# A macaron block's tiles through a longer pipeline: seven steps of feed-forward, paired heads in row halves, layer-norm on ScalarE

### What does this kernel compute?

```
def fp4_quant_dequant(x):                      # blocks of 16 along the last dim
    scale = max(max(|block|) / 6, 1e-12)
    return GRID[nearest(|x| / scale)] * sign(x) * scale      # GRID: 0 .5 1 1.5 2 3 4 6
def fp4_linear(x, w): return quant(x) @ quant(w).T
def ffn(x):           return fp4_linear(silu(fp4_linear(x, w_gate)) * fp4_linear(x, w_up), w_down)   # 256 -> 704 -> 256
def attn(x):          # 16 heads of 16, causal softmax(q k / 4) v over 512 rows, then @ W_o
x = x + 0.5 * ffn(layernorm(x))
x = x + attn(layernorm(x))
x = x + 0.5 * ffn(layernorm(x))
```

### Which lines change?

A tile's feed-forward goes through nine stages at fixed lags of 0 to 6 steps (A, Z, B, T/C, P/D, R, E) in place of four at lags of 0 to 3; the second feed-forward of an element comes one round of eight steps later. Buffers of z, its scales and h's are doubled or more, the residual is kept four elements deep and is no longer copied. A pair of heads lies in rows 0 to 63 and 64 to 127 of the operands, and each head's product reads its own half of the rows. Scores go in three rounds of both heads in two banks, in place of five units in one bank each. The mask of a diagonal block is two matmuls of 64 rows. A maximum covers both heads. The layer-norms' final scale and shift are done by ScalarE, with two more small operations on GpSimd. The steps' lists are rewritten in plain order of stages; the powers of two of h's scale and two multiplications by constants are folded away.

```diff
+S1_ROUNDS = [[(3, 0)], [(0, 0), (2, 128)], [(1, 0)]]
+S2_ROUNDS = [[(0, 0)], [(1, 0), (3, 384)], [(2, 0)]]
+    LAGS = {"A": 0, "Z": 1, "B": 2, "T": 3, "C": 3, "P": 4, "D": 4, "R": 5, "E": 6}
-        which, b, t = (0, i + 1, j) if j < 4 else (1, i - 1, j - 4)
+        which, b, t = (0, i + 1, j) if j < 4 else (1, i - 2, j - 4)
...
-                for a, i, at in S1_UNITS[u]:
-                    hd = 2 * q + a
+                pe.wait_ge(s1_max, (st.n("S1") * ROUNDS + u).value)
+                for i, at in S1_ROUNDS[u]:
                     keys = (i + 1) * P
-                    pe.matmul(bank[:, at:at + keys], q_rows[0:66, hd, i * P:(i + 1) * P], k_rows[0:66, hd, 0:keys], start=True, stop=False)
-                    last = pe.matmul(bank[:, at + i * P:at + keys], ident_bf[:, :], mask_q[:, :], start=False, stop=True)
+                    for a in range(2):
+                        rows = slice(64 * a, 64 * a + K1)
+                        pe.matmul(s1[:, a, at:at + keys], q_rows[rows, p, i * P:(i + 1) * P], k_rows[rows, p, 0:keys], start=True, stop=False)
+                    for a in range(2):
+                        rows = slice(64 * a, 64 * a + 64)
+                        pe.matmul(s1[:, a, at + i * P:at + keys], ident_half[rows, 0, :], mask_q[rows, :], start=False, stop=False)
+                    for a in range(2):
+                        rows = slice(64 * a, 64 * a + 64)
+                        last = pe.matmul(s1[:, a, at + i * P + 64:at + keys], ident_half[rows, 1, :], mask_q[rows, 0:64], start=False, stop=True)
                 last.then_inc(s1_full, 1)
...
+            def s2_round(st, u):
+                pe.wait_ge(exp_done, (st.n("S2") * ROUNDS + u).value)
...
             def step(st):            # PE, after
+                turn_h(st)
+                turn_hz(st)
+                project(st)
+                values(st)
+                turn_o(st)
+                by_key(st, 0)
+                by_query(st, 0)
+                down(st)
+                by_key(st, 1)
+                by_query(st, 1)
+                vee(st, 0)
+                vee(st, 1)
+                by_key(st, 2)
+                by_query(st, 2)
+                turn_m(st)
+                qk(st, 0, 0)
+                qk(st, 0, 1)
+                qk(st, 1, 0)
+                qk(st, 1, 1)
+                turn_go(st)
+                gate(st, 0)
+                up(st, 0)
+                gate(st, 1)
+                up(st, 1)
...
             def step(st):            # ACT, after
+                silu_unit(st, 0)
+                silu_unit(st, 1)
+                turned_h(st)
+                turned_hz(st)
+                exps(st, 0)
+                o_out(st)
+                exps(st, 1)
+                vee(st, 0)
+                vee(st, 1)
+                exps(st, 2)
+                z_shifted(st)
+                a_shifted(st)
+                z_size(st)
+                h_size(st)
+                m_high(st)
+                qk_high(st, 0, 0)
+                qk_high(st, 0, 1)
+                qk_high(st, 1, 0)
+                qk_high(st, 1, 1)
+                go_high(st)
...
-                    chain_of_a.add(dve.tensor_scalar(z[:, :], src, mean_var[:, 0, 0:1], rstd[:, 0, 1:2], ALU.subtract, ALU.mult))
+                    act.activation(z[:, n % 2, :], source(st, "A"), ACT.Identity, bias=rstd[:, n % 2, 2:3], scale=rstd[:, n % 2, 1:2]).then_inc(z_done, 1)
...
-                for a, i, at in S1_UNITS[u]:
-                    last = dve.tensor_reduce(s_max[:, n % 2, TILES * a + i:TILES * a + i + 1],
-                                             (s1_bank, u_bank)[u % 2][:, at:at + (i + 1) * P], X_AXIS, ALU.max)
+                    for i, at in S1_ROUNDS[u]:
+                        last = dve.tensor_reduce(s_max[:, n % 2, :].rearrange("p (a i) -> p a i", i=TILES)[:, :, i],
+                                                 s1[:, :, at:at + (i + 1) * P], X_AXIS, ALU.max)
```

More of the change, by code:

```diff
@@ L89, in __init__, with count @@
         self.number = {}
         so_far = {}
+        def count(group, name, s):
+            self.number[group, name, s] = so_far.get(group, 0)
+            so_far[group] = so_far.get(group, 0) + 1
         for s in range(self.first, self.last):
             for name in self.stages(s):
[L93 to L96, removed]
+                count(name, name, s)
@@ L98, in ffn @@
+        for s in range(self.first, self.last):
+            for name, late in self.ORDER:
+                if name in self.stages(s - late):
+                    for group in self.groups(name):
+                        count(group, name, s - late)
+                    self.number["before", name, s - late] = so_far.get(("all", self.RIVALS.get(name)), 0)
+                    count(("all", name), name, s - late)
     def ffn(self, s):
         i, j = s // 8, s % 8
-        which, b, t = (0, i + 1, j) if j < 4 else (1, i - 1, j - 4)
@@ new lines, in ffn, with tile, at @@
+        which, b, t = (0, i + 1, j) if j < 4 else (1, i - 2, j - 4)
+        return (which, b, t) if 0 <= b < self.NB else None
+    def tile(self, name, s):
+        return self.ffn(s - self.LAGS[name])
+    def at(self, name, s):
+        first, count, stride = self.TIMES[name]
+        b, d = (s - first) // 8 + 1, (s - first) % 8
+        return (b, d // stride) if 0 <= b < self.NB and d % stride == 0 and d // stride < count else None
+    def stages(self, s):
+        own = {name for name in self.LAGS if self.tile(name, s)} | {name for name in self.TIMES if self.at(name, s)}
+        if "E" in own:
+            own.add("E1")
+        if own & {"E", "T"}:
+            own.add("ET")
+        if own & {"G", "OPT"}:
+            own.add("GO")
+        if "C" in own:
+            own.add("U")
+        return sorted(own)
@@ L179, in n, with back, tile, at @@
             return Count(v)
-        slope = self.plan.number[group, name, self.s + 16] - v
-        if self.s + 32 < 8 * (self.plan.NB - 2):
-            assert self.plan.number[group, name, self.s + 32] == v + 2 * slope
+        period = self.plan.PERIOD
+        slope = self.plan.number[group, name, self.s + period] - v
+        if (group, name, self.s + 2 * period) in self.plan.number and self.s + 2 * period < 8 * (self.plan.NB - 1):
+            assert self.plan.number[group, name, self.s + 2 * period] == v + 2 * slope
         return Count(v, slope, self.turn)
[L185 to L199, removed]
+    def back(self, steps):
+        return Step(self.plan, self.s - steps, self.turn)
     def number(self, group, name=None):
         return self.plan.number[group, name or group, self.s]
+    def tile(self, name):
+        return self.plan.tile(name, self.s)
+    def at(self, name):
+        return self.plan.at(name, self.s)
     def batch(self, b):
-        return b if self.turn is None else self.turn * 2 + b
+        return b if self.turn is None else self.turn * (self.plan.PERIOD // 8) + b
 def macaron_kernel(nc, x, wq, wk, wv, wo, wgate, wup, wdown, out):
@@ L308, in macaron_kernel @@
         eps, neg_half = cst[:, 0:1], cst[:, 1:2]
-        gate_undo, h_floor, y_undo, score_mul, o_undo = (cst[:, c:c + 1] for c in range(2, 7))
+        gate_undo, h_floor, up_mul, score_mul, o_undo = (cst[:, c:c + 1] for c in range(2, 7))
         spare = cst[:, 8:9]
@@ L361, in by_block, with source @@
             return ap.rearrange("p (b o) -> p b o", o=BLOCK)
+        def source(st, name):
+            which, b, t = st.tile(name)
+            return x_in[:, t, :] if which == 0 else x_res[:, b % 4, t, :]
         w_tiles = [(m, min(P, F - r), r) for m in (0, 1) for r in range(0, F, P)]
@@ L413, in settle, with send @@
                 sp.wait_ge(made, 12)
[L415 removed]
+            def send(st, half, a):
                 name = "QK"[a] + str(half)
[L422 to L426, removed]
[L427 to L431 removed]
@@ L433, in step, with spread @@
-            def step(st):
-                stack(st, 0, 1)
-                stack(st, 1, 0)
+                if st.has(name):
+                    sp.wait_ge(mix_free, (st.n("mix", name) + 1).value)
+                    settle()
+                    sp.dma_start(bounce[a, half], (q_parts, k_parts)[a][:, :, :]).then_inc(bounced[a][half], 16)
+            def spread(st, half, a):
+                name = "QK"[a] + str(half)
+                if st.has(name):
+                    sp.wait_ge(bounced[a][half], ((st.n(name) + 1) * 16).value)
+                    settle()
+                    for r, part in enumerate(((0, 0, 1), (0, 1, 0))[a]):
+                        for c in range(2):
+                            at = 64 * c + DH * r
+                            sp.dma_start((q_rows, k_rows)[a][at:at + DH, 4 * half:4 * half + 4, :],
+                                         bounce[a, half].rearrange("(h c d) l t -> l c d h t", c=2, d=DH)[part, c]).then_inc(stacked[a][half], 16)
@@ new lines, in rows @@
+            def rows(st):
+                if st.has("M"):
+                    b, p = st.at("M")
```

(225 more changed lines are left out.)

829 lines of the change are left out of this document (325 added, 504 removed), and 3 rows, old and new, of the table TIMES.

### Where does the old version spend its time?

The page is one execution under the profiler, slowest core; times in us unless marked ns, Lnnn a source line. Parts: engine busy times, 40 slices in busy tenths (PEclk is TensorE's granted clock), DMA queues, the critical chain, the costliest instruction groups (busy, mean ns, idle before and its releaser), DMA issues.

```text
span 4327.2 us, 99674 instructions
## 1 busy us (share of the span) xinstructions
PE 3723.6 (86%) x30756; PEld 2360.9 (55%) x30756; DVE 3614.5 (84%) x10322; ACT 2843.9 (66%) x4652; POOL 1930.9 (45%) x2326
## 2 busy tenths in 40 slices
PE   1688988989889898888999898898989989889886
PEld 0345555555555555555555555555555555555553
DVE  6668888888888888888888888888888888888875
ACT  2356666766667666666767676676666777676663
POOL 2324444444444444444444444444444444444423
PEclk9789999999999999999999999999999999999997
DMA  1111111111111111111111111111111111111110
GB/s 35 30 31 32 31 33 40 39 39 25 40 24 39 40 39 32 31 31 34 39 39 39 26 39 24 40 39 39 26 37 25 39 39 40 33 32 34 24 37 9
DMA packets 140813, 145.43 MB, mean 34 GB/s; under 512 B 22880, under 2 KB 123616, under 8 KB 140256
## 3 DMA queue, kind: packets, MB, share of 16 engines
q1 hardware_dynamic: 140256, 138.55, 14.5%
HBM read 87.10 MB, written 50.33 MB: 32 GB/s over the span
## 4 chain that ended last, share of the span: by engine, by line
PE 62%; DVE 12%; issue 11%; ACT 9%; POOL 4%; DMA 1%; DVEq 1%; ACTq 0%; SPq 0%; POOLq 0%
PE mix L675 12%; PE pv_bank L658 7%; PE mix L539 7%; PE g_bank L539 5%; PE s_bank L539 4%; PE s_bank L559 4%; PE s_bank L577 4%; PE trb L594 3%; PE tra L594 2%; PE g_bank L577 2%; PE u_bank L559 2%; PE u_bank L539 2%; ACT hT L789 2%; DVE s_max L997 2%; PE s_bank L578 1%
## 5 line engine op out<-in xcount | busy, mean ns | idle before, releaser
L997 DVE TENSOR_REDUCE s_max<-s_bank 128x1 f32<-128x256 f32 (+3 forms) x1280 | 559.2, 470 | 103.8 <-PE s_bank L560 98.6
L675 PE MATMUL mix<-wd_p,hT 128*128 128x256 f16 (+1 forms) x4608 | 633.3, 279 | 6.4 <-ACT hT L789 3.4
L483 POOL TENSOR_TENSOR rstd<-mean_var,cst 128x1 f32<-128x1 f32 x384 | 146.7, 382 | 1033.6 <-DVE mean_var L1099 887.6
L784 ACT ACTIVATE probs<-s_bank,cst 128x512 f32<-128x512 f32 x768 | 533.4, 695 | 102.3 <-PE s_bank L578 99.7
L675 PEld LDWEIGHTS mix<-wd_p,hT 128*128 128x128 f16 (+1 forms) x4608 | 415.3, 99 | 146.4 <-issue 60.4
L997 DVE TENSOR_REDUCE s_max<-u_bank 128x1 f32<-128x128 f32 (+2 forms) x768 | 368.6, 508 | 147.1 <-PE u_bank L560 146.6
L502 POOL TENSOR_TENSOR h_scaled<-h,h_rec 128x704 f32<-128x704 f32 x256 | 354.7, 1386 | 272.5 <-DVE h_rec L1062 271.8
L559 PE MATMUL s_bank<-k_rows,q_rows 66*128 66x256 f16 (+3 forms) x1280 | 349.2, 314 | 127.7 <-DVE h L1011 69.6
L490 POOL TENSOR_TENSOR h_parts<-h_q,h_mul_hi 128x704 f16<-128x704 f16 x256 | 364.1, 1422 | 203.6 <-DVE h_mul_lo L1130 203.6
L490 POOL TENSOR_TENSOR z_parts<-z_q,z_mul_hi 128x256 f16<-128x256 f16 x256 | 157.5, 615 | 576.1 <-DVE z_mul_lo L1047 576.1
L658 PE MATMUL pv_bank<-probs,v_aug 128*32 128x512 f32 (+3 forms) x4096 | 386.1, 449 | 32.2 <-issue 32.2
(11 more groups left out here) (199 smaller groups left out, 9995.6 us busy)
## 6 DMA issues: line engine op xcount, KB each, us to landing
q_rows<-bounce SPq DMA_DIRECT2D x256, 128.0 KB, 3.7
k_rows<-bounce SPq DMA_DIRECT2D x256, 128.0 KB, 3.7
x_in<-in_L_attn_x_dram SPq DMA_DIRECT2D x128, 128.0 KB, 2.0
bounce<-q_parts SPq DMA_DIRECT2D x64, 256.0 KB, 2.1
bounce<-k_parts SPq DMA_DIRECT2D x64, 256.0 KB, 2.1
out_dram<-y_out SPq DMA_DIRECT2D x128, 128.0 KB, 2.3
q_rows<-m_hi SPq DMA_DIRECT2D x256, 2.0 KB
q_rows<-m_lo SPq DMA_DIRECT2D x256, 2.0 KB
```

The source lines that it names most:

```text
L675: last = pe.matmul(mix[:, 0:D], hT[0:f_rows[c], n % 2, c, a, :], wd_p[0:f_rows[c], c, b, :], start=(c == 0 and p == 0), stop=(c == KF - 1 ...
L784: act.activation(probs[:, q % 4, u, :], (s2_bank, g_bank)[u % 2][:, :], ACT.Exp, scale=score_mul).then_inc(exp_done, 1)
L997: last = dve.tensor_reduce(s_max[:, n % 2, TILES * a + i:TILES * a + i + 1], (s1_bank, u_bank)[u % 2][:, at:at + (i + 1) * P], X_AXIS, ALU ...
```

### What were the times without the change?

| | before |
|---|---|
| time, median of 3 runs | 4326.0 us (4324.99 to 4326.27) |
| span of the profiled execution | 4327.2 us |
| PE busy | 3723.6 us (86%), 30756 matmuls |
| DVE busy | 3614.5 us (84%), 10322 instructions |
| ACT busy | 2843.9 us (66%), 4652 instructions |
| POOL busy | 1930.9 us (45%), 2326 instructions |
| chain that ended last, by engine | PE 62%, DVE 12%, issue 11%, ACT 9%, POOL 4% |
| HBM | read 87.10 MB, written 50.33 MB, 32 GB/s |

### What happened to the run time?

The kernel now needs 19.2% more time.

The changed kernel takes 5156.4 us (median of 4, 5146.89 to 5161.02) against 4326.1 us before (4324.99 to 4328.47): a ratio of 1.1918, 95% interval 1.1901 to 1.1935. The forecast was 3885 us.

A forecast was written before the change was run, and what follows sets the result against it. PE and DVE were taken as neck and neck; a step of PE work plus bank waits, less fillers, falls from 15.8 to 13.9 us. Over 256 steps that gains 490 us, less 50 for the ends: 3885 us, range 3640 to 4160.

The forecast's parts named there:

- PE's wait for DVE's half of the turned rows: PE's wait for DVE's second half of the turned rows, over half its 1.5 us idle a step; deeper pipeline ends it.
- Pairs in row halves: On PE, a pair's heads may run side by side; score and mask columns fall from over 7,000 to some 4,100 a step.
- PE's work: PE's busy time per step, said to fall by 1.3 us from 14.3 to 13.0 through paired scores and masks.
- Work on DVE: DVE's busy time per step, said to fall from 13.8 to about 11 us.
- the terms named for it: DVE's savings: normalisations 0.40 us, and 1.46 in half the steps; small scale operations some 0.9; maxima perhaps 0.4.
- The maxima: On DVE, eight maxima a step become four twice as long, saving perhaps 0.4 us.
- The waits of the score rounds: Each round fills both banks, so PE waits: 0.9 us for an exponential, 0.3 to 0.5 more at the gate.
- the wait on the exponential: PE's third score round waits for an exponential of 1,024 elements, an estimated 0.9 us idle.
- the wait ahead of the gate and up projections: PE's further idle time at the gate, put at 0.3 to 0.5 us.
- fillers: Fillers were to hide part of PE's waits, bringing a step from some 14.3 to 13.9 us.
- the ends: At the run's ends, 12 more, mostly light, steps were to cost an estimated 50 us.
- The way named for a slower end: Unpaired heads, masks costing 0.4 us, every round waiting: 16.6 us a step, some 4,580 us; slower by over 0.2% at 0.05.

### Why was the prediction wrong?

The forecast was 3885 us, 10% faster; the kernel took 5156 us, 19% slower.

**The main cause.** The order of work within a step closed a ring through four in-order engines that is longer than the work of any of them. The mean and variance of the layer-norms stand behind the third maximum in VectorE's list; GpSimd waits for them in the middle of its list, and has h's scaling as its last entry; ScalarE waits for the root and for h_scaled before it goes on to the next step's silu, on which the next scores and maxima hang. ScalarE waited for GpSimd's results 689 us (497.9 + 144.5 + 46.6) of 3,000, 4.4 us of a step of 19.1. In the kernel before it was 245 us, 1.3 us of a step of 16.0, and GpSimd scaled h ahead of both roots. With h's scaling moved up in GpSimd's list and ScalarE's normalisations taken one step later, and nothing else changed, the kernel took 4148.9 us: 1007 us less, and 4% under the kernel before. Each of the two moves alone gave 357 and 66 us.

**The step that failed** is that the deeper pipeline ends PE's wait for DVE's half of the turned rows and brings no such wait of its own, and with it the sum that took a step as PE's busy time plus the waits of its own banks. It counted lags and buffers: a result is used a step or more later, so nobody need wait. But an engine here takes its list in order, and the wait for a result that is not urgent holds up everything behind it. PE was idle for 4.9 us of a step, where the sum had 0.9. The forecast weighed the work of each engine and not the order of the new lists, and that order was there to read in the change. The particular wait for the turned rows did shrink, from 156 to 49 us of 3,000; a wait of 264 us for the turned maxima took its place.

**Pairs in row halves: right.** The two products of 512 columns of a pair, which share no rows, took 0.39 us together, and the masks behind them began 0.21 us after the pair did. Six products of 512 columns over all rows took 1.46 us in the same step, about 0.21 us for each further one, so a pair in sequence would have held the masks back by an estimated 0.43 us. The Trainium skill, page "TensorE: Matmul & The Clock Gate", section "Measured speedup vs the span model", counts a packed group as one matmul and some 4 ns for each further one; the trace agrees in kind, with 0.39 us for the pair. PE's work was forecast at 13.0 us a step; with the ring opened it was 12.9. In the kernel after it was 14.2, since the ring's idle stretches lowered the granted clock from 0.95 to 0.89 (0.96 with the ring opened), and a down projection right behind such a stretch took 3.5 us for its first 16 matmuls, against 2.0 us at full clock with the ring opened.

**Work on DVE: the saving was sized by durations that overlap.** DVE was forecast to lose 2.8 us a step, from 13.8 to about 11, though the terms named for it add up to 2.4. The durations of all its lines, added up over 3,000 us, fell by 2.7 us a step, from 16.0 to 13.2; but its busy time, the union, fell only from 13.8 to 12.2. Before, 2.1 us of a step were operations that ran over one another, after it was 1.0. The maxima gave 0.4 us (3.6 to 3.2), as forecast. ScalarE was forecast near 11 and took 11.4. Neither engine's work entered the sum of the forecast.

**The waits of the score rounds: the size.** With the ring opened PE was idle 2.6 us of a step of 15.5 (501 of 3,000 us), where the forecast had left 0.9 (13.9 less 13.0). Its own terms were sized well: 0.9 us for the wait on the exponential measured 0.8, and 0.3 to 0.5 us for the wait ahead of the gate and up projections measured 0.3 (55.1 us). What it put at nothing were the scores by query waiting for the maxima (64.4 us, 0.3 a step) and the bank of the projections (103.6 us, 0.5 a step), and some 0.6 us a step went to the transfers of operands and to pauses behind which the profile shows no releaser. The 0.4 us that "fillers" were to hide of the waits did not come off. So even without the ring a step is 15.5 and not 13.9 us, which over 256 steps is worth some 400 us. The forecast's own sum had left 327 us for the ends (3885 less 256 times 13.9), since it went from 4326 and a step before of 15.8 us, which over 3,000 us is 16.0; with the ring opened the ends take about 180 (4148.9 less 256 times 15.5). The two errors, some 410 up and 147 down, make the 264 us between 3885 and 4148.9; the ring makes the other 1007 of the miss.

**The way named for a slower end** (paired heads one after the other, costlier masks, every round waiting for its reader, 4,580 us) is not what happened; the ring was not among the rivals.

**What stays open.** The turned maxima moved up alone gave 175 us, which fits a part of the ring that runs through them, but no run separates it; moved up on top of the other two they were not tried. What the parts of the change would do on the old lists was not tried either, so how much of the 4% gained with the ring opened is due to which part stays open.

### What carries over to other kernels?

Deeper lags do not separate engines whose lists are in order: write down for each entry what it waits for and what stands behind it, and follow these edges round the step until they close; the step can't be shorter than the longest ring. An operation that nobody needs soon, but that itself waits for a late result, belongs at the end of a list or one step later, and one whose inputs are early and whose reader is next belongs at the front. The sign of the ring in this profile was that every engine's busy share fell at once; there two cuts that do little alone can be worth much together, so try them together before either is dismissed.

### What did the runs show of the hardware?

ScalarE's activation with scale and bias from a column of memory took 0.60 us for 256 elements, its absolute value with a constant scale 0.42 us for as many. The Trainium skill, page "ScalarE: Activation LUTs", section "What ACT_TABLE_LOAD costs", says that each such operand adds about 0.093 us; the trace agrees (0.18 us for two). A switch of tables took 1.28 us and silu began 1.29 us after the load did, so nothing was paid here beside the load itself. VectorE's two normalisations of the same shape had taken 0.40 and 1.46 us, and on ScalarE both take 0.60 us. In the same 3,000 us before, each of the 94 long ones began some 0.06 us behind the start of GpSimd's multiplication of h by the high half of its scale (h_parts) and ended some 0.15 us behind its end. The two engines, before:

```profile
2052.41 1.37 POOL L490 TENSOR_TENSOR h_parts<-h_q,h_mul_hi 128x704 f16<-128x704 f16 x1
```

```profile
2052.47 1.45 DVE L1139 TENSOR_SCALAR za<-x_mid,mean_var,rstd 128x256 f32<-128x256 f32 x1 [0.45 <-POOL rstd L485]
```

None of the 187 short ones began while such a multiplication ran. The long duration thus looks like a wait for GpSimd rather than work; no run moved one without the other. GpSimd's smallest operations, 128 x 1, took 0.19 us each and its power 0.55 us, so that the two roots with their shifts made 2.4 us of the ring.
